# Experts: the token shares of the later chunks spread by DMA instead of TensorE products

### What does this kernel compute?

```python
def _experts(x_flat, Wg, Wu, Wd):
    g = jax.nn.silu(jnp.einsum('nc,eci->nei', x_flat, Wg))
    u = jnp.einsum('nc,eci->nei', x_flat, Wu)
    return jnp.einsum('nei,eic->nec', g * u, Wd)

def _moe(x, Wgate, expert_bias, Wg, Wu, Wd, sWg, sWu, sWd):
    ...
    shared = jnp.mean(_experts(xf, sWg, sWu, sWd), axis=1)
    logits = xf @ Wgate + expert_bias
    probs = jax.nn.softmax(logits, axis=-1)
    topk_p, topk_i = jax.lax.top_k(probs, K)
    topk_p = topk_p / jnp.sum(topk_p, axis=-1, keepdims=True)
    comb = jnp.sum(jax.nn.one_hot(topk_i, E, dtype=xf.dtype) * topk_p[..., None], axis=1)
    routed = jnp.einsum('ne,nec->nc', comb, _experts(xf, Wg, Wu, Wd))
    return (shared + routed).reshape(b, t, c)
```

### Which lines change?

In the second and third chunk the share rows no longer come from a product. The turned shares (8 rows of 384 tokens in plain fp32) are copied out of PSUM, written to a tensor in HBM, and read back with every partition getting all rows, in two transfers: the rows of experts 1 and 2, then of 3 to 8. VectorE then reads the share from SBUF. The turn of the next chunk's shares and ScalarE's copy move from place 7 to place 8, the turn ahead of the down products there. For these chunks the turn takes the shares themselves, 8 columns, and not a split pair of 16, so VectorE's two splitting operations fall away. The first chunk keeps its products. Beside that, two semaphores of each attention layer are made one (`lnz` is counted in `rz`), with the same order of work.

```diff
@@ -1309,7 +1309,7 @@
         "logit is_top rank first others is_second rank2 second_best share1 share2 comb".split())}
     per_tile = {w: sb(f"m_{w}", [P, TILES]) for w in "top best top2 best2 diff ratio total weight1 weight2".split()}
     comb_parts = sb("m_comb_parts", [P, TILES, 2, EXPERTS], F32R)
-    comb_rows = [sb(f"m_comb_rows{i}", [P, CHUNK], F32R) for i in range(2)]
+    comb_rows, share_lines = sb("m_comb_rows", [P, CHUNK], F32R), sb("m_share_lines", [EXPERTS, CHUNK])
 
     stage = Parts()
...
@@ -1353,6 +1354,9 @@
     silu = [sb(f"m_silu{i}", [P, width]) for i in range(2)]
     gated = sb("m_gated", [P, width])
     hidden = [sb(f"m_hidden{i}", [P, width]) for i in range(2)]
+    share_out = nc.dram_tensor("m_share_out", [chunks, EXPERTS, width], F32).ap()
+    spread_shares = sb("m_spread_shares", [P, EXPERTS, width])
+    FIRST = 2
     hidden_parts = [[sb(f"m_hidden{i}_{k}", [P, width], F32R) for k in range(2)] for i in range(2)]
     xn_parts = [first_parts, [sb(f"m_xn1_{k}", [P, DT, width], F32R) for k in range(2)]]
     out = [sb(f"m_out{i}", [P, DT, width]) for i in range(2)]
@@ -1362,8 +1366,12 @@
     y = [ps[:, 2, :], ps[:, 3, :]]
     share, misc = ps[:, 6, :], ps[:, 7, :]
     LOADS = (ALL_E + 1) // 2
-    ROUTE = 20
+    ROUTE, ROUTE_LATER = 20, 18
     places = range(ALL_E)
+
+    def routed(n):
+
+        return ROUTE + ROUTE_LATER * (n - 1) if n > 0 else 0
 
     def seqs_of(n):
 
...
@@ -1426,11 +1434,14 @@
 
     def turn_shares(pe, n):
 
-        pe.wait_ge(sem["route"], ROUTE * (n + 1))
+        pe.wait_ge(sem["route"], routed(n + 1))
         pe.wait_ge(sem["lnsq"], min(n + 2, chunks))
         for i in range(tiles):
-            mm = pe.matmul(misc[0:2 * EXPERTS, i * P:(i + 1) * P],
-                           comb_parts[:, i].rearrange("p a e -> p (a e)").bitcast(F32), ident[:], start=True, stop=True)
+            if n == 0:
+                mm = pe.matmul(misc[0:2 * EXPERTS, i * P:(i + 1) * P],
+                               comb_parts[:, i].rearrange("p a e -> p (a e)").bitcast(F32), ident[:], start=True, stop=True)
+            else:
+                mm = pe.matmul(misc[0:EXPERTS, i * P:(i + 1) * P], comb[:, i, :], ident[:], start=True, stop=True)
         mm.then_inc(sem["combT"], 1)
 
     def gate_up(pe, c, p, i):
@@ -1449,13 +1460,34 @@
                                    start=(j == 0 and k == 0), stop=(j == 2 and k == DT - 1))
             mm.then_inc(sem["gate" if w == 0 else "up"], 1)
 
-    def spread_share(pe, c, p, i):
-
-        pe.wait_ge(sem["rows"], c + 1)
-        need(pe, sem["hidden"], ALL_E * c + i)
-        if c == 0 and i == 1:
+    def spread_share(pe, i):
+
+        pe.wait_ge(sem["rows"], 1)
+        need(pe, sem["hidden"], i)
+        if i == 1:
             pe.wait_ge(second_sem["x2"], seqs)
-        pe.matmul(share[:, 0:width], expert_rows[:, i - 1, :], comb_rows[p][:], start=True, stop=True).then_inc(sem["share"], 1)
+        pe.matmul(share[:, 0:width], expert_rows[:, i - 1, :], comb_rows[:], start=True, stop=True).then_inc(sem["share"], 1)
+
+    def lines_out(sp, n):
+
+        sp.wait_ge(sem["rows"], n + 1)
+        sp.dma_start(share_out[n], share_lines[:]).then_inc(sem["lines"], 16)
+        sp.wait_ge(sem["lines"], 16 * n)
+
+    def spread_lines(sp, n, name, own):
+
+        if n > 1:
+            sp.wait_ge(sem["hidden"], ALL_E * (n - 1) + own.stop + 1)
+        sp.dma_start(spread_shares[:, own], share_out[n, own].unsqueeze(0).to_broadcast([P, own.stop - own.start, width])).then_inc(
+            sem[name], 16)
+
+    def share_of(engine, c, i):
+
+        if c == 0:
+            engine.wait_ge(sem["share"], i)
+            return share[:, 0:width]
+        engine.wait_ge(sem["spread_first"] if i <= FIRST else sem["spread_other"], 16 * c)
+        return spread_shares[:, i - 1]
 
     def down(pe, c, p, i):
 
...
@@ -1540,6 +1572,8 @@
         dve.tensor_tensor(share2[:], second_best[:], spread(weight2[:], 2, EXPERTS), ALU.mult).then_inc(route, 1)
         dve.wait_ge(route, r + 17)
         dve.tensor_tensor(comb[:], share1[:], share2[:], ALU.add).then_inc(route, 1)
+        if n > 0:
+            return
         dve.wait_ge(route, r + 18)
         dve.tensor_copy(comb_parts[:, :, 0, :], comb[:]).then_inc(route, 1)
         dve.wait_ge(route, r + 19)
...
@@ -1556,8 +1590,7 @@
             return
         dve.tensor_tensor(gated[:], gu[b][1][:, 0:width], silu[b][:], ALU.mult).then_inc(sem["gated"], 1)
         dve.wait_ge(sem["gated"], EXPERTS * c + i)
-        dve.wait_ge(sem["share"], EXPERTS * c + i)
-        dve.tensor_tensor(hidden[b][:], gated[:], share[:, 0:width], ALU.mult).then_inc(sem["hidden"], 1)
+        dve.tensor_tensor(hidden[b][:], gated[:], share_of(dve, c, i), ALU.mult).then_inc(sem["hidden"], 1)
 
     def finish(dve, c, p):
 
...
@@ -1603,12 +1636,15 @@
         act.wait_ge(sem["diff"], n + 1)
         act.activation(ratio[:], diff[:], ACT.Exp).then_inc(sem["ratio"], 1)
 
-    def share_rows(act, n, q):
-
-        act.wait_ge(sem["zero"], 1)
+    def share_rows(act, n):
+
         act.wait_ge(sem["combT"], n + 1)
-        need(act, sem["share"], EXPERTS * (n - 1))
-        act.activation(comb_rows[q][0:2 * EXPERTS], misc[0:2 * EXPERTS, 0:width], ACT.Copy).then_inc(sem["rows"], 1)
+        if n == 0:
+            act.wait_ge(sem["zero"], 1)
+            act.activation(comb_rows[0:2 * EXPERTS], misc[0:2 * EXPERTS, 0:width], ACT.Copy).then_inc(sem["rows"], 1)
+        else:
+            need(act, sem["lines"], 16 * (n - 1))
+            act.activation(share_lines[:], misc[0:EXPERTS, 0:width], ACT.Copy).then_inc(sem["rows"], 1)
 
     def silu_gate(act, c, p, i):
 
...
-        dve.tensor_tensor(hidden[end.b][:, cols], gated[:, cols], share[:, cols], ALU.mult).then_inc(sem["end_hidden"], 1)
+        dve.tensor_tensor(hidden[end.b][:, cols], gated[:, cols], share_of(dve, end.c, end.i)[:, cols], ALU.mult).then_inc(sem["end_hidden"], 1)
 
     def end_high(act, part):
 
...
@@ -1895,6 +1931,9 @@
                         M.load_experts(sp, s - 1)
                 stores = [0, 0]
                 for c in range(chunks - 1):
+                    M.lines_out(sp, c + 1)
+                    M.spread_lines(sp, c + 1, "spread_first", slice(0, M.FIRST))
+                    M.spread_lines(sp, c + 1, "spread_other", slice(M.FIRST, EXPERTS))
                     M.store(sp, c, c % 2)
                     stores[c % 2] += 1
                 for t in range(DT):
...
@@ -2064,8 +2103,10 @@
                         if c == 0 and i == 0:
                             B.project_out(pe, last, 0)
                             B.project_out(pe, last, 1)
-                        if i > 0:
-                            M.spread_share(pe, c, p, i)
+                        if c == 0 and i > 0:
+                            M.spread_share(pe, i)
+                        if i == ALL_E - 1 and c + 1 < chunks:
+                            M.turn_shares(pe, c + 1)
                         if i >= 2:
                             M.down(pe, c, p, i - 2)
                         elif c > 0:
@@ -2075,8 +2116,6 @@
                                 M.logits(pe, c + 1)
                             if i == 5 and c + 2 < chunks:
                                 M.mean_square(pe, c + 2)
-                            if i == 7:
-                                M.turn_shares(pe, c + 1)
                 M.down(pe, chunks - 1, (chunks - 1) % 2, ALL_E - 2)
                 for part in M.end_parts:
                     M.end_down_high(pe, part)
...
@@ -2324,6 +2363,8 @@
                         M.silu_gate(act, c, p, i)
                         if c == chunks - 1 and i == ALL_E - 1:
                             break
+                        if i == ALL_E - 1:
+                            M.share_rows(act, c + 1)
                         M.hidden_high(act, c, p, i)
                         if c + 1 < chunks:
                             if i == 1 and c + 2 < chunks:
@@ -2336,8 +2377,6 @@
                                 if c + 2 < chunks:
                                     M.inv_rms(act, c + 2)
                                 act.preload_act_table_set("silu_and_others")
-                            if i == 7:
-                                M.share_rows(act, c + 1, 1 - p)
                 for part in M.end_parts:
                     M.end_high(act, part)
```

More of the change, by code:

```diff
@@ L597, in inv_sums @@
         act.wait_ge(sem["z"], PAIRS * (s + 1))
-        act.activation(z[:], z[:], ACT.Ln).then_inc(sem["lnz"], 1)
-        act.wait_ge(sem["lnz"], s + 1)
+        act.activation(z[:], z[:], ACT.Ln).then_inc(sem["rz"], 1)
+        act.wait_ge(sem["rz"], 2 * s + 1)
         act.activation(rz[:], z[:], ACT.Exp, scale=-1.0).then_inc(sem["rz"], 1)
@@ L641, in divide @@
     def divide(pool, s):
-        pool.wait_ge(sem["rz"], s + 1)
+        pool.wait_ge(sem["rz"], 2 * (s + 1))
         need(pool, sem["fc"], s)
@@ L1205, in inv_sums @@
         act.wait_ge(sem["oz"], s + 1)
```

(31 more changed lines are left out.)

### Where does the old version spend its time?

One profiled execution on the slowest core, in us unless ns is written; L12 is line 12 of the kernel. 1 busy time (PEld: TensorE's weight loads), 2 busy tenths in 40 slices (PEclk: granted clock), 3 DMA queues, 4 the chain that ended last, 5 costly groups with the idle time before them and its releaser, 6 DMA issues.

```text
span 409.6 us, 9953 instructions; the slowest of 8 cores (405.5 to 409.6 us)
## 1 busy us (share of the span) xinstructions
PE 358.4 (88%) x3776; PEld 308.8 (75%) x3776; DVE 244.6 (60%) x663; ACT 230.6 (56%) x529; POOL 160.5 (39%) x193
## 2 busy tenths in 40 slices
PE   4486488888888778999999999989699989999996
PEld 4375376777767557798888879876579979998996
DVE  5143878888986936574957667563542543543433
ACT  1054256686676546586887879685565353343321
POOL 2244535655451533342545142333303732433331
PEclk9686689999999969999999999999999999999999
DMA  7978785546651040444352532314000000100101
GB/s 172 253 183 160 165 194 126 120 93 120 130 120 26 9 110 0 102 106 111 107 151 76 139 80 77 95 26 102 15 2 2 2 1 2 38 2 0 38 2 38
DMA packets 22526, 33.73 MB, mean 82 GB/s; under 512 B 5916, under 2 KB 14012, under 8 KB 22480
## 3 DMA queue, kind: packets, MB, share of 16 engines
q1 hardware_dynamic: 20896, 31.84, 32.3%
q0 software_dynamic: 864, 0.85, 1.4%
q10 hardware_dynamic: 720, 0.41, 0.4%
HBM read 18.54 MB, written 5.90 MB: 60 GB/s over the span
## 4 chain that ended last, share of the span: by engine, by line
PE 47%; issue 15%; ACT 11%; POOL 10%; DVE 7%; SPq 5%; DMA 4%; ACTq 0%; POOLq 0%; DVEq 0%
PE psum L1448 10%; PE psum L1474 5%; SPq L804 5%; PE psum L1006 3%; PE psum L884 3%; PE psum L867 2%; DMA e_pos<-in_pos 2%; PE psum L913 2%; ACT b_stack_b L1174 2%; PE psum L330 2%; PE psum L947 2%; POOL a_rest L633 1%; PE psum L450 1%; PE psum L953 1%; PE psum L948 1%
## 5 line engine op out<-in xcount | busy, mean ns | idle before, releaser
L1448 PE MATMUL psum<-m_xn,m_up 128*128 128x384 f32 x324 | 61.5, 339 | 0.0
L1448 PEld LDWEIGHTS psum<-m_xn,m_up 128*128 128x128 f32 x324 | 56.2, 188 | 0.9 <-issue 0.6
L1645 POOL TENSOR_TENSOR m_hidden<-m_hidden,m_hidden 128x384 fp32r<-128x384 f32 x26 | 26.9, 1034 | 56.0 <-ACT m_hidden L1624 56.0
L1624 ACT ACTIVATE m_hidden<-m_hidden 128x384 fp32r<-128x384 f32 x26 | 13.7, 526 | 46.9 <-DVE m_hidden L1560 41.0
L1557 DVE TENSOR_TENSOR m_gated<-psum,m_silu 128x384 f32<-128x384 f32 x23 | 12.8, 557 | 40.2 <-PE psum L1448 25.8
L1230 POOL TENSOR_TENSOR b_with_cos<-b_raw,b_rope_cos 128x720 f32<-128x720 f32 x8 | 14.1, 1763 | 54.3 <-ACT b_raw L1156 54.3
L1474 PE MATMUL psum<-m_hidden,m_down 128*128 128x384 f32 x156 | 31.2, 336 | 0.0
L592 ACT ACTIVATE a_prob<-psum 128x576 f32<-128x576 f32 x32 | 20.8, 649 | 15.1 <-PE psum L420 14.8
L330 PE MATMUL psum<-a_xn,a_wqk 128*128 128x144 f32 x128 | 22.8, 336 | 5.4 <-DVE a_xn L465 3.1
L1474 PEld LDWEIGHTS psum<-m_hidden,m_down 128*128 128x128 f32 x156 | 27.5, 188 | 0.0
L1190 ACT ACTIVATE b_prob<-psum 128x512 f32<-128x512 f32 x32 | 19.0, 593 | 13.6 <-PE psum L953 13.6
(11 more groups left out here) (250 smaller groups left out, 1003.9 us busy)
## 6 DMA issues: line engine op xcount, KB each, us to landing
a_stacks<-a_spill SPq DMA_DIRECT2D x48, 144.0 KB, 4.1
a_spill<-a_part SPq DMA_DIRECT2D x32, 144.0 KB, 3.0
b_stacks<-b_nope SPq DMA_DIRECT2D x64, 72.0 KB, 2.1
b_stacks<-b_roped_hi SPq DMA_DIRECT2D x32, 72.0 KB, 2.0
b_stacks<-b_roped_lo SPq DMA_DIRECT2D x32, 72.0 KB, 2.0
m_raw_up<-in_up SPq DMA_DIRECT2D x4, 512.0 KB, 4.0
m_raw_down<-in_down SPq DMA_DIRECT2D x4, 256.0 KB, 4.1
h<-in_txt SPq DMA_DIRECT2D x2, 448.0 KB, 6.5
```

What stands on the lines that cost most here:

```text
L1448: mm = pe.matmul(gu[b][w][:, 0:width], up_parts[a][:, i, k, w, :], xn_parts[p][x][:, k, :], start=(j == 0 and k == 0), stop=(j == 2 and k ...
L1645: pool.tensor_tensor(hidden_parts[b][1][:], hidden[b][:], hidden_parts[b][0][:].bitcast(F32), ALU.subtract).then_inc(sem["lo"], 1)
```

### How long did it take before?

| what | value |
|---|---|
| time before, median of 2 runs | 410.97 us (410.82 to 411.11) |
| the profiled execution: time | 411.42 us |
| its span, slowest core (core 2) | 409.6 us |
| spans of the eight cores | 405.5 to 409.6 us |
| TensorE busy, whole span | 358.4 us (88%) |
| window 345 to 375 us (30 us): TensorE busy | 29.26 us |
| the same window: VectorE, ScalarE, GpSimd busy | 14.99, 12.03, 11.95 us |
| the same window: granted clock, mean busy share of the DMA engines | 1.00, 0.04 |

### Faster or slower?

New time over old: 0.9913, so faster.

The changed kernel takes 407.75 us (median of 11 runs) against 410.62 us (median of 10 runs of the kernel before beside it). The ratio is 0.9913, with a 95% interval of 0.9891 to 0.9935, so 3.6 us less (2.7 to 4.5). The medians are over all runs, while the ratio leaves out runs in which a die stood at a lower clock, which is why 3.6 is not the difference of the two medians, 2.9. The forecast was 406.3 us, a gain of 4.7.

What follows compares the result with a forecast made beforehand. The prediction took TensorE to set the pace in the expert stage, with ScalarE, VectorE and GpSimd following. Removed products (2.7 us) and moved turns (2.0 us) gave 411.0 - 4.7 = 406.3 us, range 404.6 to 409.3.

Steps and rivals of the forecast that it cites:

- Each product stands on the chain with 0.17 us, 2.7 us for 16.: Expert stage, second and third chunk: removing 16 spreading products from TensorE's chain, 0.17 us each, gains 2.7 us.
- A place later the gate products cover the wait; 1.0 us gained per turn.: Both turns, moved past place 7: gate products of place 8 cover TensorE's wait for VectorE; 2.0 us gained for both.
- Nothing of the trip through HBM is on the path.: Share transfers after each turn: two rows take 3 to 4 us, wanted after 9; six take 9, wanted after 15.
- The sum.: Whole kernel: 2.7 us from removed products plus 2.0 us from moved turns, 4.7 us gained, 411.0 to 406.3 us.
- The feared loss: Place 3: six-row transfer nearer 15 us than 9, TensorE stands 5 us per chunk, 416 us; slower by over 2%: 0.04.

### Why was the prediction right, and where a step of it failed?

The main cause of the 3.6 us: TensorE, which sets the pace in the expert stage, has 16 products of 0.17 us less and no longer waits (0.60 us each time) for the shares ahead of the two turns. On cores that do not wait for a transfer the expert stretch went from 93.2 to 89.0 us; on the slowest core of the profiled execution it went to 90.7 us, since there the transfers hold TensorE after all.

Each part, alone and on top of the other (expert stretch in us, from the first gate product to the last halved down products, of cores that no late transfer and no lower clock disturbs):

| | turn at place 7 | turn at place 8 |
|---|---|---|
| spreading products | 93.2 | 92.1 |
| shares by DMA | 90.7 | 89.0 |

**"Each product stands on the chain with 0.17 us, 2.7 us for 16."** Right, and with a condition. Places went from 3.29 to 3.12 us. With the turn left in its old place the shares by DMA brought 2.5 us, with the turn moved 3.1 us; what makes up the 0.4 us above 2.7 was not itemised. In the second chunk the old turn waits for VectorE's routing, which the shorter places do not make faster: TensorE's idle time ahead of it grew from 0.60 us to 1.82 us, so there the removed products turned into a wait. Ahead of the first turn the idle time fell instead, from 0.60 to 0.17 us, as two splitting operations of VectorE fall away with the change; the 2.5 us contain that.

**"A place later the gate products cover the wait; 1.0 us gained per turn."** The mechanism is right: with the turn moved alone, the idle time ahead of it was gone and every core's stretch was 1.1 us shorter. The size was too high, and already in the forecast's own terms: 1.6 us less a turn of 0.7 to 0.8 is 0.8 to 0.9, not 1.0. The move is worth 1.1 us alone and 1.7 us together with the DMA, for both turns, where 2.0 were forecast. A turn takes 0.75 us and makes the down group behind it 0.2 us longer, 0.95 us where 0.7 to 0.8 were taken; and in the second chunk the gate group at place 8 comes so early that it waits for the hidden values of place 6.

**"Nothing of the trip through HBM is on the path."** This step failed, on a part of the cores, and in two ways. The two rows were to land in 3 to 4 us and took 4.1 to 6.6, for the most part because the six rows were issued right behind them: with the second transfer held back until the first had landed, the two rows took 3.4 to 4.1 us. And the time that they have was put at 9 us after the turn, from three places of 3.1 us. VectorE is ready for the first row 7.1 us after the turn on every core; 9.2 us is what it has with the turn left at place 7, and with that no core waited for a transfer. (For the six rows 15 us were taken, and 13.4 are there.) With the copy and the write ahead of them, the two rows landed 5.5 to 9.3 us after the turn. Nor does TensorE's lead of two places over the hidden values make up for it: at place 1 VectorE has the residual add of the finished chunk behind the product that reads the first row, and TensorE needs that add done to begin the new chunk's down products at place 2. On core 0 VectorE waited 1.94 us for the rows and TensorE 1.11 us for the add. With the add put ahead of that product, all eight cores have 89.0 us, two of them with rows 1.4 to 1.5 us late, and the kernel took 406.9 us against 411.3 (ratio 0.9889, 0.9853 to 0.9925). The intervals of this kernel and of the change (0.9891 to 0.9935) overlap, so that the wait is lost and regained is shown by the traces, core by core, and not by the times.

**The sum.** 4.7 us were forecast, 4.2 us are there where no core waits, and 0.1 to 2.4 us of these are given back on cores 0 to 3 and 6. The measured gain, 3.6 us (2.7 to 4.5), fits a mix of these. The feared loss, with VectorE held by the six rows and TensorE by some 5 us per chunk, did not come: they landed in 7.2 to 9.5 us and no core waited for them.

### What carries over to other kernels?

When a wait is put on an engine that seems to have slack, look at what stands behind it in that engine's own order: the slack is that of the most urgent instruction queued behind, not that of the waiting one. Count that slack with the change in place: a step moved later to hide one wait takes its time from the transfer behind it, here 2.1 of 9.2 us. If two transfers go out together and one is wanted first, holding the second back until the first has landed may bring the first 1 to 2 us earlier. Work taken off the engine that sets the pace counts only up to the next point where it waits for another engine, so look for such a point and move it with the same change.

### What did the hardware show that was not expected?

Work removed from TensorE can cost its clock. With the spreading products gone and the turns left in place, TensorE stood idle for 1.82 us on every core, and on four of the eight the granted clock then was 0.50, the level of 1.2 GHz, for 3.4 us: their expert stretch was 92.3 to 92.8 us where the others had 90.7. Why these four and not the others is left open.

A VectorE operation with both inputs in SBUF can stand behind a GpSimd operation. The product with the share reads SBUF alone since the change, and at place 4 of the second chunk it takes 1.30 us instead of 0.56, ending after GpSimd's subtraction; the comparison of routing that follows takes 0.92 us where it was 0.18. Timeline of core 4 after the change:

```profile
351.55 1.83 POOL L1670 TENSOR_TENSOR m_xn<-m_xn,m_xn 128x768 fp32r<-128x768 f32 x1
351.91 0.56 DVE L1591 TENSOR_TENSOR m_gated<-psum,m_silu 128x384 f32<-128x384 f32 x1 [1.97 <-PE psum L1459]
352.50 1.30 DVE L1593 TENSOR_TENSOR m_hidden<-m_gated,m_spread_shares 128x384 f32<-128x384 f32 x1
...
354.43 1.01 POOL L1681 TENSOR_TENSOR m_hidden<-m_hidden,m_hidden 128x384 fp32r<-128x384 f32 x1 [1.05 <-ACT m_hidden L1660]
354.56 0.92 DVE L1539 TENSOR_TENSOR m_is_top<-m_logit,m_top 128x24 f32<-128x24 f32 x1
```

The product of line 1591, which has one input in PSUM, runs in its usual 0.56 us during the same GpSimd operation, while line 1593 ends 0.42 us after it and line 1539 right behind the next one. The Trainium skill (SBUF — State Buffer, Who interferes with whom) says that a VectorE instruction with two SBUF inputs contends with a GpSimd instruction that reads SBUF. Its section "SBUF: two separate sides" adds that whichever of the two starts first has the shared ports for the whole instruction, and that the other is fully blocked. These rows agree in which operation is late, and roughly in how much: a full wait would put the two ends 0.56 and 0.18 us behind GpSimd's, and they are 0.42 and 0.04 us behind, with ends on GpSimd that the profile gives only roughly. Moving the share from PSUM to SBUF thus opened this path for one product per run of the stage. The late comparison stands on the chain of waits that ends at the gate group of place 8; what it costs TensorE was not measured by itself.

The same contention stood ahead of the turns before the change. VectorE's last addition of the shares (line 1542, both inputs in SBUF) takes 0.18 us in the first chunk's routing and 0.88 us beside a GpSimd subtraction. Timeline of core 2 before the change:

```profile
304.38 0.18 DVE L1542 TENSOR_TENSOR m_comb<-m_share 128x24 f32<-128x24 f32 x1
...
368.63 1.04 POOL L1645 TENSOR_TENSOR m_hidden<-m_hidden,m_hidden 128x384 fp32r<-128x384 f32 x1 [2.25 <-ACT m_hidden L1624]
368.83 0.88 DVE L1542 TENSOR_TENSOR m_comb<-m_share 128x24 f32<-128x24 f32 x1
```

These 0.7 us are more than the 0.60 us that TensorE then waited for the shares. So an order of work in which the addition does not meet the subtraction might have removed that wait without moving the turn; no run tried it.
